# Folding the zero-row sums of a graph attention layer to 64 columns instead of 32 before the reduction

**Trace summary.** The page is one execution under the profiler, slowest core; times in us unless marked ns, Lnnn a source line. Parts: engine busy times, 40 slices in busy tenths (PEclk is TensorE's granted clock), DMA queues, the critical chain, the costliest instruction groups (busy, mean ns, idle before and its releaser), DMA issues.

```text
span 2506.1 us, 52578 instructions
## 1 busy us (share of the span) xinstructions
PE 2355.8 (94%) x15168; PEld 1678.5 (67%) x15168; DVE 1928.7 (77%) x4968; ACT 1984.1 (79%) x4648; POOL 1566.1 (62%) x2014
## 2 busy tenths in 40 slices
PE   6999999999999999999599999999999999999998
PEld 5666666666666666665466777667777677676775
DVE  4887787788777778877477878778787787777776
ACT  5888888888888888887477877878788787788875
POOL 5233443333344343331389888899888888889887
PEclk9999999999999999999799999999999999999999
DMA  5444344445334434432533434334343343523432
GB/s 153 106 114 103 100 129 124 114 106 131 106 99 109 131 106 124 113 88 66 166 94 70 112 106 131 94 79 115 106 131 89 75 125 106 131 76 83 129 77 64
DMA packets 168810, 268.24 MB, mean 107 GB/s; under 512 B 26192, under 2 KB 78416, under 8 KB 168528
## 3 DMA queue, kind: packets, MB, share of 16 engines
q1 hardware_dynamic: 168528, 264.87, 40.2%
HBM read 88.61 MB, written 25.17 MB: 45 GB/s over the span
## 4 chain that ended last, share of the span: by engine, by line
PE 45%; ACT 2%; POOL 2%; issue 1%; DVE 0%; SPq 0%; DMA 0%; ACTq 0%; DVEq 0%; POOLq 0%
PE m_ps L820 15%; PE t_ps L921 14%; PE o_ps L875 7%; PE s_ps L904 6%; ACT probs L617 1%; POOL halves L499 1%; POOL halves L494 1%; PE m_ps L858 1%; PE m_ps L836 1%; ACT pt L605 1%; PE m_ps L831 1%; SPq L371 0%; ACT h L536 0%; POOL x L476 0%; DMA x_next<-between_dram 0%
## 5 line engine op out<-in xcount | busy, mean ns | idle before, releaser
L804 DVE CUSTOM_DVE_ANT_0 masked<-s_ps,bias 128x512 f32<-128x512 f32 x1536 | 1049.5, 687 | 294.8 <-PE s_ps L904 256.6
L617 ACT ACTIVATE probs<-masked,neg_max 128x512 f32<-128x512 f32 x1536 | 1106.3, 721 | 196.6 <-DVE neg_max L804 177.0
L921 PEld LDWEIGHTS t_ps<-ident,probs 128*128 128x128 f32 x6144 | 717.2, 141 | 572.0 <-ACT probs L617 439.4
L921 PE MATMUL t_ps<-ident,probs 128*128 128x128 f32 x6144 | 961.5, 279 | 89.5 <-ACT probs L617 70.7
L605 ACT ACTIVATE pt<-t_ps 128x512 f32<-128x512 f32 x896 | 533.1, 595 | 238.2 <-PE t_ps L921 224.2
L904 PE MATMUL s_ps<-qk_stack 96*128 96x512 f32 x1536 | 667.7, 435 | 16.8 <-DVE neg_max L804 10.3
L494 POOL TENSOR_TENSOR halves<-masked 128x256 f32<-128x256 f32 x768 | 549.3, 735 | 108.4 <-DVE neg_max L804 89.6
L499 POOL TENSOR_TENSOR halves<-halves 128x512 f32<-128x512 f32 (+2 forms) x576 | 476.9, 828 | 45.2
L786 DVE COPY pt<-t_ps 128x512 f32<-128x512 f32 x640 | 438.7, 685 | 69.7 <-PE t_ps L921 66.0
L875 PE MATMUL o_ps<-pt,v_sb 128*32 128x512 f32 x3072 | 409.5, 607 | 1.7 <-issue 1.7
L485 POOL TENSOR_TENSOR x<-x,update 128x512 f32<-128x512 f32 x48 | 61.4, 1280 | 558.5 <-DVE update L755 558.5
(11 more groups left out here) (76 smaller groups left out, 2906.3 us busy)
## 6 DMA issues: line engine op xcount, KB each, us to landing
qk_stack<-qk_parts SPq DMA_DIRECT2D x1152, 128.0 KB, 2.3
bias<-in_adj_dram SPq DMA_DIRECT2D x32, 1024.0 KB, 8.0
x_next<-in_x_dram SPq DMA_DIRECT2D x64, 192.0 KB, 3.3
x<-in_x_dram SPq DMA_DIRECT2D x64, 192.0 KB, 2.9
between_dram<-x SPq DMA_DIRECT2D x64, 192.0 KB, 2.1
x_next<-between_dram SPq DMA_DIRECT2D x64, 192.0 KB, 3.4
x<-between_dram SPq DMA_DIRECT2D x64, 192.0 KB, 3.1
out_dram<-x SPq DMA_DIRECT2D x64, 192.0 KB, 3.6
```

The costliest lines, as they stand in the source:

```text
L617: nc.scalar.activation(probs[:, n % 4, :], masked[:, n % 4, :], ACT.Exp, bias=neg_max[:, g.slot(), u, t:t + 1], scale=-1.0, accum_out=sums ...
L804: nc.vector.tensor_tensor_reduce(out=masked[:, n % 4, :], in0=s_ps[:, n % 2, :], in1=bias[:, g.slot(), t, :], scale=negate, scalar=BIG, op ...
L921: last = nc.tensor.transpose(t_ps[:, n % T_BANKS, c * P:(c + 1) * P], probs[:, n % 4, c * P:(c + 1) * P], ident[:])
```

**Timings so far.**

| what | before |
|---|---|
| time, median of 3 runs | 2507.57 us (2505.73 to 2507.87) |
| profiled execution, its own time | 2507.85 us |
| span of its trace | 2506.1 us |
| TensorE matmuls busy over the span | 2355.8 us, 94% |
| VectorE busy | 1928.7 us, 77% |
| ScalarE busy | 1984.1 us, 79% |
| GpSimd busy | 1566.1 us, 62% |
| mean granted TensorE clock | 0.988 |

**Task.**

```python
h = jnp.maximum(_layernorm(x, axis=-1), 0.0)
q = (x @ Wq.T).reshape(b, n, NUM_HEADS, HEAD)      # x is h here; k and v alike, v with a bias
bias = (spatial_encoding + edge_encoding)[:, None] # both are adj
scores = jnp.einsum('bqhd,bkhd->bhqk', q, k) * scale + bias
row_nonzero = jnp.any(scores != 0, axis=-1, keepdims=True)
scores = jnp.where(row_nonzero, scores, -jnp.inf)
p = jax.nn.softmax(scores, axis=-1)
p = jnp.nan_to_num(p)
out = jnp.einsum('bhqk,bkhd->bqhd', p, v).reshape(b, n, h)
return out @ Wo.T + bo
```

**Patch.** The last of GpSimd's three folds of each head (64 columns to 32) is left out, and VectorE's reduction reads 64 columns of each tile instead of 32. The counts of the waits follow.

```diff
                 if t == T - 1:
                     pool.wait_ge(halved, g.count(STEPS, n + 1))
-                    for level, w in enumerate((N // 4, N // 8, N // 16)):
+                    for level, w in enumerate((N // 4, N // 8)):
                         nc.gpsimd.tensor_tensor(halves[:, u % 2, :, 0:w], halves[:, u % 2, :, 0:w],
                                                 halves[:, u % 2, :, w:2 * w], ALU.add).then_inc(folded, 1)
-                        pool.wait_ge(folded, g.count(3 * H, 3 * u + level + 1))
+                        pool.wait_ge(folded, g.count(2 * H, 2 * u + level + 1))
...
-                            dve.wait_ge(folded, of.count(3 * H, 3 * u + 3))
-                            nc.vector.tensor_reduce(total[:, of.slot(), u, :], halves[:, u % 2, :, 0:N // 16], AX.X,
+                            dve.wait_ge(folded, of.count(2 * H, 2 * u + 2))
+                            nc.vector.tensor_reduce(total[:, of.slot(), u, :], halves[:, u % 2, :, 0:N // 8], AX.X,
                                                     ALU.add).then_inc(total_done, 1)
```

**Forecast.** The prediction took TensorE to bound the second layer, with about 33 us idle in a 1150 us read. A fifth of that coming back gave 2507.6 - 6.5 = 2501 us, between 2491 and 2511.

**Outcome.** New time over old: 0.9974, so close to no change.

The changed kernel takes 2502.0 us (median; before on the same chips 2508.45 us), a ratio of 0.9974 with a 95% interval of 0.9968 to 0.9981: 4.8 to 8.0 us faster. Its profiled execution took 2502.5 us at a span of 2500.7 us, against 2506.1 us before.

A forecast was written before the change was run, and what follows sets the result against it.

The forecast's parts named there:

- TensorE sets the pace, and about a fifth of its 33 us of idle time in the second layer comes back: Second layer: TensorE's matmuls are busy 1116.62 of 1150 us; a fifth of the 33 us idle returns, 6.5 us off the kernel.
- VectorE's waits for the folds shrink by 23 us at least, and by more where GpSimd carries a backlog from head to head: Second layer: VectorE's 42 waits for GpSimd's folds, 60.6 us in all, each shrink by 0.54 us, 23 us at least.
- The waits removed lie at the boundary of graphs: Second layer: the removed VectorE waits, 23 us at least, stand at graph boundaries, where TensorE's idle time can follow from them.
- The wider reduction costs 0.13 us each, 25 us in all, mostly in idle time of VectorE: VectorE's reduction, 192 heads of the second layer: 0.13 us more each, 25 us, mostly within its 240 us of idle time.
- On the other side: the 25 us delay `masked` where it is due next, 2516 us: VectorE, second layer: other waits matter, a third of its added 25 us reaches TensorE, giving 2516 us; chance of slower 0.11.

**Why the prediction was right, and where its steps were not.**

**The main cause.** VectorE stood still for GpSimd's folds with `masked` tiles behind it, and TensorE lost time for want of them. GpSimd was the pace of steps 15 to 23 of a graph in the second layer: with three folds and its side work a head cost it 6.59 us, VectorE stood still up to 2.1 us in front of the reduction, and TensorE's transposition in step 22 came 0.40 us later in the graph than it does without the third fold. Three runs that end or shorten this standing still each bring that transposition to 33.85 us after the graph's start, against 34.25: the third fold left out alone, the third fold kept but made after the one that the reduction needs, and the reduction moved one step back with all folds in place. The last of these leaves GpSimd as busy as it was (1566.9 us) and takes 2501.3 us, a ratio of 0.9981 to the kernel before: what is bought is the end of a wait, not less work of GpSimd. In the changed kernel 0.32 us per graph remain of it at the end, 78.72 to 78.40 us, 4.5 us for graphs 2 to 15. The first and the last graph gain 0.73 and 0.72 us behind a longer wait of the same kind (2.4 and 2.3 us, now 1.3 us each). That makes 5.9 of the 6.5 us measured, and the rest lies within the interval of the measurement. The two traces differ by 1.4 us more in the first graph, where the trace before shows a stretch at the lower clock (granted at 0.50 from 1282.8 to 1286 us) and the trace after none; that part is not shown to belong to the change.

**The forecast of 2501 us** (measured 2502.0) had the path right: shorter waits of VectorE, earlier `masked` and `probs`, an earlier TensorE. That the size came out so closely was in part luck. The forecast took these steps:

- *TensorE sets the pace, and about a fifth of its 33 us of idle time in the second layer comes back.* The size came out, and it was the estimate that carried the sum, but the fifth was worked out from no row. Nor were the 33 us all that could be given back: the idle time in 1150 us fell by only 1.3 us (33.4 to 32.1), and 22 more matmuls fit into the stretch, since part of the loss was counted as busy time. The time per graph shows the gain.
- *VectorE's waits for the folds shrink by 23 us at least, and by more where GpSimd carries a backlog from head to head.* They fell from 60.6 to 8.4 us in that stretch: the backlog was the larger part. With the third fold still made, but behind what the reduction needs, they fell by 23 us over the layer (69.1 to 46.2). The waits shrank by 52 us and the whole kernel by 6.5: TensorE had other work in hand during most of them. In the fifth graph 4.4 us of waits became 0.6, and 0.40 us of that reached TensorE's step 22.
- *The waits removed lie at the boundary of graphs.* They do not. In the fifth graph they stood at steps 15, 19 and 23 of 48 (0.45, 2.13 and 1.83 us), where GpSimd also adds the row bias, and the other graphs between the first and the last have them at the same places.
- *The wider reduction costs 0.13 us each, 25 us in all, mostly in idle time of VectorE.* 280 ns became 412, so the price was right. Most of it did fall into idle time, but a reduction that stands in TensorE's way is paid in full. In the changed kernel that is the one of step 31: TensorE is 0.48 us ahead at step 30, 0.35 at step 33 and 0.32 at the end, while with the fold left out, the short reduction and `kept` with one input it keeps what it has (0.44 us at step 30, 0.45 at step 33). With the wider reduction alone, all folds kept, three of a graph's reductions are paid, 0.31 us per graph, and the kernel takes 2517.9 us, a ratio of 1.0047; much of the rest comes with stretches at the lower clock, eight in its second layer against two before.
- *On the other side: the 25 us delay `masked` where it is due next, 2516 us.* That is about the 2517.9 us of the half of the change that costs, made alone, though only some 5 us of it are the delay itself, not the 8 that the prediction gave it.

**What the prediction did not see** is that the gain hangs on a third thing. The fold left out alone, with the short reduction, takes 2505.7 us, hardly less than before (ratio 0.9993, interval up to 1.0002), and all of that in the first and the last graph. `kept`, an operation of VectorE on 128x16 elements with two inputs in SBUF that sets the factor of a dropped row to zero, then comes up at step 29 while GpSimd's fold runs, takes 0.61 us where 0.17 is possible, and TensorE stands still for 0.54 us behind it, so that the gain of step 22 is lost at step 30. Made as a reciprocal with one input, it takes 0.24 us under the same fold, and a graph takes 78.29 us instead of 78.73, the kernel 2500.7 us. The longer reduction of the change moves GpSimd's fold by about 0.13 us, and `kept` comes through in 0.17 us as that fold begins. With the reduction moved one step back it takes 0.53 us, and all but 0.11 of the 0.47 us that TensorE has won by step 28 are lost there. That the change is worth 6.5 us and not 2 is in this sense a matter of a tenth of a microsecond, and nothing in the rows chosen for the prediction could have told it; the minimum and the maximum of that operation's time in the trace before could have told that it is at risk.

**What to carry to other kernels.**

Find the steps in which an engine off the critical path falls behind, and ask which in-order engine stands in front of its result: shortening the last piece that it waits for, or asking for the result one step later, is worth what the bottleneck engine loses there, not the sum of the waits. Then read the durations of the small operations of VectorE with two SBUF inputs while GpSimd is at work: where the median is several times the minimum, their place decides more than their size. Read the gain as time per period, place by place, not as idle time, and look at the first and the last period by themselves. And undo the parts of a change one by one; here neither part alone gives what both together give.

**What the runs showed of the hardware.**

Operations of VectorE with two inputs in SBUF stood still for GpSimd's additions, and the time shows as a longer instruction, not as idle time. Both kinds in the trace before, and `size` after (min/median/max in ns):

```profile
L726 DVE SCALAR_TENSOR_TENSOR size<-neg_max,total x48: 263/622/881, 1272.6 to 2488.2; 128x16 f32<-128x16 f32 x48
```

```profile
L735 DVE SCALAR_TENSOR_TENSOR kept<-size,rsum x48: 162/449/831, 1278.5 to 2489.2; 128x16 f32<-128x16 f32 x48
```

```profile
L726 DVE SCALAR_TENSOR_TENSOR size<-neg_max,total x48: 109/118/650, 1271.8 to 2481.0; 128x16 f32<-128x16 f32 x48
```

Of the 96 operations of before, 81 took over 0.26 us, and each of the 81 ended 0.03 to 0.04 us after an instruction of GpSimd ended. Reciprocals of the same 128x16 elements, with one input, took 241 to 252 ns throughout. The Trainium skill, page "SBUF — State Buffer", section "SBUF: two separate sides", says that VectorE with two SBUF inputs and a GpSimd operation that reads SBUF share a port pair under an exclusive lock, and that the later one blocks until the other's instruction is done; the ends of the 81 agree with it. Right at the start of GpSimd's instruction the trace does not tell which came first: `kept` was free (0.17 us) with the fold's recorded start 0.01 us ahead of its own in the changed kernel, and blocked (0.61 us) with 0.15 us in the kernel with the fold left out alone.

TensorE's granted clock fell to its lower level, 1.2 GHz, in single stretches of about 3.5 us of the second layer, mostly behind the pauses of steps 28 and 29, and a graph with such a stretch took about 1.1 us more (80.15 against 79.03 us in the kernel with the wider reduction alone). Such a stretch follows in some graphs and not in others with pauses of the same length.
